# Outer products of a linear attention with the heads innermost

**Trace summary.** The page is one execution under the profiler, slowest core; times in us unless marked ns, Lnnn a source line. Parts: engine busy times, 40 slices in busy tenths (PEclk is TensorE's granted clock), DMA queues, the critical chain, the costliest instruction groups (busy, mean ns, idle before and its releaser), DMA issues. The chain is left out here.

```text
span 2395.6 us, 39270 instructions
## 1 busy us (share of the span) xinstructions
PE 2098.3 (88%) x13282; PEld 1217.3 (51%) x13282; DVE 1504.1 (63%) x4621; ACT 1388.9 (58%) x2655; POOL 464.5 (19%) x687
## 2 busy tenths in 40 slices
PE   2599999996998999999934399999999799999997
PEld 1234333332776767676722143333333477777775
DVE  5688888891248778877886578888876122333331
ACT  2277778774555666665622167777757455555552
POOL 1032323222003211221122122223222100000000
PEclk9599999996999999999976569999969799999998
DMA  2313031202000000000000212121200200000001
GB/s 76 49 22 52 14 51 16 40 1 71 1 1 1 1 1 1 2 1 1 1 0 0 41 31 38 26 41 24 41 14 2 71 1 1 1 0 0 0 0 36
DMA packets 35847, 46.05 MB, mean 19 GB/s; under 512 B 7330, under 2 KB 26324, under 8 KB 35668
## 3 DMA queue, kind: packets, MB, share of 16 engines
q1 hardware_dynamic: 34448, 43.09, 9.6%
q10 hardware_dynamic: 1220, 0.68, 0.1%
HBM read 12.29 MB, written 2.10 MB: 6 GB/s over the span
## 5 line engine op out<-in xcount | busy, mean ns | idle before, releaser
L495 ACT ACTIVATE f_pt<-ps 128x512 f32<-128x512 f32 (+3 forms) x1536 | 658.9, 501 | 304.3 <-PE ps L448 295.6
L538 DVE CUSTOM_DVE_ANT_0 f_junk<-ps,sb_mask 128x256 bf16<-128x256 f32 (+3 forms) x1024 | 451.1, 486 | 121.8 <-PE ps L419 118.4
L933 ACT ACTIVATE f_experts_h<-ps,sb_fcols 128x512 f32<-128x512 f32 x512 | 334.5, 687 | 274.1 <-PE ps L831 270.5
L917 PE MATMUL ps<-f_w,f_experts_h 128*128 128x128 f32 x4096 | 490.0, 279 | 0.0
L917 PEld LDWEIGHTS ps<-f_w,f_experts_h 128*128 128x128 f32 x4096 | 479.9, 195 | 17.5 <-issue 13.2
L448 PE MATMUL ps<-f_qt,f_ka 32*128 32x512 f32 (+3 forms) x1536 | 453.4, 458 | 32.9 <-ACT f_pt L495 30.8
L831 PE MATMUL ps<-sb_ft,f_w 128*128 (+1 forms) x1024 | 467.3, 601 | 4.3 <-issue 2.2
L419 PE MATMUL ps<-f_ka,f_qs 32*128 32x512 f32 (+3 forms) x1536 | 354.7, 470 | 70.6 <-DMA f_ka<-f_raw 39.9
L1158 DVE SCALAR_TENSOR_TENSOR f_experts_acc<-ps,f_experts_shares,f_experts_acc 128x128 f32<-128x128 f32 x512 | 144.0, 344 | 382.7 <-PE ps L917 382.7
L462 PE MATMUL ps<-f_pt,f_va 128*9 128x512 f32 (+3 forms) x3072 | 350.2, 531 | 0.1
L544 DVE TENSOR_REDUCE f_partial<-ps 128x2 f32<-128x1024 f32 x256 | 309.5, 1219 | 31.0 <-PE ps L419 29.1
(11 more groups left out here) (136 smaller groups left out, 1805.2 us busy)
## 6 DMA issues: line engine op xcount, KB each, us to landing
f_qs<-f_hi SPq DMA_DIRECT2D x256, 32.0 KB
f_ka<-f_hi SPq DMA_DIRECT2D x256, 32.0 KB
f_w<-in_L_ffn_w SPq DMA_DIRECT2D x32, 256.0 KB, 5.4
f_xt<-sb_ft SPq DMA_DIRECT2D x8, 512.0 KB, 2.9
f_qs<-f_raw SPq DMA_DIRECT2D x128, 32.0 KB
f_ka<-f_raw SPq DMA_DIRECT2D x128, 32.0 KB
sb_x<-in_L_attn_q_x SPq DMA_DIRECT2D x4, 512.0 KB, 7.5
out_dram<-sb_x SPq DMA_DIRECT2D x1, 2048.0 KB, 8.7
```

The source lines that it names most:

```text
L495: nc.scalar.activation(pt[:, slot(n, it.x), head_of(it, a), 0:width], bank(bank_at(it, a), width), ACT.Exp, scale=SCALE).then_inc(bank_don ...
L538: last = nc.vector.tensor_tensor_reduce(junk[:, it.du % 2, a, 0:width], ps[:, at + a * BANK:at + a * BANK + width], mask[:, BANK - width:B ...
L917: last = nc.tensor.matmul(ps[:, col:col + P], h1[:, (k - 1) % 2, c, t * P:(t + 1) * P], w2s[:, k - 1, c, :], start=c == 0, stop=c == FC - 1)
L933: nc.scalar.activation(h1[:, k % 2, c, :], bank(c), ACT.Gelu_apprx_tanh, bias=fcols[:, k * FC + c:k * FC + c + 1]).then_inc(s["gelu"], 1)
```

**Timings so far.**

| What | Value |
|---|---|
| Time, median of three | 2392.85 us |
| Profiled execution: time, span | 2397.32 us, 2395.6 us |
| PE (TensorE) busy | 2098.3 us, 88% |
| DVE (VectorE) busy | 1504.1 us, 63% |
| ACT (ScalarE) busy | 1388.9 us, 58% |
| POOL (GpSimd) busy | 464.5 us, 19% |
| 1140 to 1200 us: PE, DVE, POOL busy | 57.91, 48.39, 9.53 us |
| 1200 to 1260 us: PE, DVE, POOL busy | 22.66, 50.52, 16.62 us |

**Reference program.**

```python
fq = jax.nn.elu(q) + 1.0
fk = jax.nn.elu(k) + 1.0
kv = jnp.einsum('bhnd,bhne->bnde', fk, v)      # summed over the heads h
qkv = jnp.einsum('bhnd,bnde->bhne', fq, kv)
k_sum = fk.sum(axis=1)
qk = jnp.einsum('bhnd,bnd->bhn', fq, k_sum)
attn = qkv / (qk[..., None] + 1e-06)
```

**Change tried.**

`pr1` is laid out as features of k, entries of v, heads, where it was heads, features of k, entries of v. GpSimd writes it in a row in both. Its two inputs keep their layout: before, its innermost loop read one feature of k again and again and nine entries of v in a row; now it steps over the heads, 8 elements at a time through `feat` and 9 at a time through `vx`. VectorE's sum over the heads reads 16 neighbouring elements where it stepped by 72. Nothing else differs.

```diff
--- before.py
+++ after.py
@@ -734,7 +734,7 @@
                 z, zt = own("z", [P, 4, D]), own("zt", [P, BANK])
                 qk, low, feat = (own(n, [P, 4, 2 * D]) for n in ("qk", "low", "feat"))
                 vx = own("vx", [P, 4, H, VW])
-                pr1, pr2 = own("pr1", [P, 2, H, HD, VW]), own("pr2", [P, H, VW, HD])
+                pr1, pr2 = own("pr1", [P, 2, HD, VW, H]), own("pr2", [P, H, VW, HD])
                 kv, res, den = own("kv", [P, HD, VW]), own("res", [P, H, VW]), own("den", [P, H])
                 os_, ot, z2, ht = own("os", [P, 4, D]), own("ot", [P, BANK]), own("z2", [P, 4, D]), own("ht", [P, BANK])
                 h2, ys, zx = own("h2", [P, FC, BANK]), own("y", [P, 4, D]), own("zx", [P, 4, D])
@@ -1053,7 +1053,7 @@
                         k = m * 4 + t
                         done(dve, "outer", k)
                         nc.vector.tensor_reduce(kv[:, :, :].rearrange("p d e -> p (d e)"),
-                                                pr1[:, t % 2, :, :, :].rearrange("p h d e -> p (d e) h"), AX.X, ALU.add).then_inc(s["kv_summed"], 1)
+                                                pr1[:, t % 2, :, :, :].rearrange("p d e h -> p (d e) h"), AX.X, ALU.add).then_inc(s["kv_summed"], 1)
                         done(dve, "kv_summed", k)
                         fq = feat[:, t, 0:D].rearrange("p (h a d) -> p h a d", a=1, d=HD)
                         kvt = kv[:, :, :].rearrange("p (a d) e -> p a e d", a=1)
@@ -1178,10 +1178,10 @@
                                 m = n - BB
                                 done(pool, "featured", m)
                                 done(pool, "kv_summed", m * 4 + t - 2)
-                                fk = feat[:, t, D:2 * D].rearrange("p (h d a) -> p h d a", h=H, a=1)
-                                v = vx[:, t, :, :].rearrange("p h (a e) -> p h a e", a=1)
-                                nc.gpsimd.tensor_tensor(pr1[:, t % 2, :, :, :], fk.to_broadcast([P, H, HD, VW]),
-                                                        v.to_broadcast([P, H, HD, VW]), ALU.mult).then_inc(s["outer"], 1)
+                                fk = feat[:, t, D:2 * D].rearrange("p (h d a) -> p d a h", h=H, a=1)
+                                v = vx[:, t, :, :].rearrange("p h (a e) -> p a e h", a=1)
+                                nc.gpsimd.tensor_tensor(pr1[:, t % 2, :, :, :], fk.to_broadcast([P, HD, VW, H]),
+                                                        v.to_broadcast([P, HD, VW, H]), ALU.mult).then_inc(s["outer"], 1)
                             if A in on and t == 1:
                                 m = n - A
                                 done(pool, "norm0", m)
```

**After the run.** New time over old: 1.0131, so slower.

The kernel after takes 2420.03 us, the median of four runs (2410.87 to 2437.04), against 2390.11 us of the kernel before in the same comparison; the ratio is 1.0131 with a 95% interval of 1.0068 to 1.0194. It is 30 us slower, and by the lower end of the interval still 16 us.

The account below looks back on a forecast made before the run. TensorE was taken to set the pace beside the experts, VectorE behind the last ones. About 20 us won by the sum was to cancel against VectorE's waits for GpSimd's longer product, giving 2393 us, range 2371 to 2416.

Parts of the forecast that it names:

- What bounds the stage: Linear attention: TensorE sets the pace beside the experts, waiting for VectorE 1.95 and 2.50 us a step; VectorE behind the last.
- What the sum gains: VectorE's sum over heads, read in a row: 0.88 us off each of 32 tiles, 28 us at most, about 20 us counted.
- the discount for one sum in four: One sum in four gains nothing, as the multiply behind it waits for GpSimd's element-wise pair anyway; three give 2.6 us a step.
- What the product costs: GpSimd's product with stepping inputs: estimated 3.3 us, between 2.8 and 4.7 us, which is 1.1 us more than before.
- How VectorE pays: VectorE is held behind GpSimd's longer product about twice a step: 2.2 us lost against 2.6 us won.
- the prediction's case of a 4.4 us product: Strides take GpSimd's product to 4.4 us: each step loses 1.8 us, the last 6 us, time 2411 us; slower had chance 0.32.
- the way to the other side: The strongest way for the forecast of no change to fail: the kernel gets slower, 2411 us, through a 4.4 us GpSimd product.
- The last step: First product waited for openly, two later ones collide: loses about 2 us, or 6 us if the product takes 4.4 us.

**Why the prediction was wrong.**

The prediction said 2393 us, no change, with 2371 to 2416 us as its range; the kernel took 2420.03 us, 1.3% more than before. The cause is that GpSimd's product, now reading both inputs with steps of 8 and 9 elements, takes 4.4 us where it took 2.2 us, and some of VectorE's operations on SBUF data that come up meanwhile are held until the running GpSimd instruction ends: the addition to the divisor (L1065), the division (L1071), the last step of a layer norm's moments (L786) and the multiply by q's features (L1060). The sums over heads and features (L1055, L1063) and the reciprocal (L1067) are not. The product alone, with VectorE's sum still stepping, made the kernel 50 us slower (2440.19 us); the sum alone made it 29 us faster (2361.05 us).

- **What bounds the stage: right as far as it was used.** The prediction had TensorE set the pace beside the experts, with about two waits a step for VectorE, and VectorE set it behind them. In the kernel after one such wait, for the normalised tile `zf`, is 5.27 us where it was 1.95 us, and over six steps all of TensorE's direct waits for VectorE rose from 20.6 to 35.3 us: VectorE's delay reaches TensorE.

- **What the sum gains: 0.88 us a tile was right, the discount for one sum in four was near in size but not in its reason.** The sum went from 2234 to 1345 ns, and the prediction counted three of four sums, 2.6 us a step and 20 us in all. With the sum alone changed the kernel gained 29 us (interval 0.9827 to 0.9944, which holds both). VectorE was busy 3.0 us a step less, of the 3.6 us that four sums give. The multiply by q's features behind the second tile's sum was thought to wait for GpSimd's two element-wise operations in any case (2.58 us before). With the sum over earlier, it came ahead of the second of them, L1192, and GpSimd waited, 3.25 us for an operation of 1.27 us. So the next product started just before L1065, which then took 1.88 us instead of 0.67. Who comes first changed, and a wait of the kernel before was not a fixed cost. The prediction also had no term for TensorE's clock: in that run it was 0.99 instead of 0.96 in the first six steps, and TensorE was busy 12.1 us less; whether that belongs to the change or to the runs' scatter stays open.

- **What the product costs: this is the step that failed.** GpSimd's product with stepping inputs was estimated at 3.3 us, between 2.8 us for two inputs read in a row and 4.7 us with VectorE's ratio for steps. It took 4.4 us. That the gain and the cost cancel rested on this number. With both inputs read in a row, and the rest of the kernel after unchanged, it took 2.6 us and the kernel 2363.84 us: the low end, meant as the least, was 0.2 us too high for rows (and its own rate of 2.5 ns for each of 1152 elements gives 2.9 us, not 2.8), and the steps cost 1.7 times as much, close to VectorE's 1.65 (2.235 to 1.353), which the prediction had and then only took as an upper bound. The Trainium skill, "GPSIMD Engine Reference", section "Performance pitfalls for Q7 kernels", gives about 1.9 against 2.9 cycles for each element, half as much again, once the inner step is above 8 bytes. Here the steps are 32 and 36 bytes and this trace shows 1.7 times, 2.6 to 4.4 us, with both inputs stepping. The measurement decides.

- **How VectorE pays: right in kind, counted too low.** The prediction saw that VectorE's division is let in only when GpSimd has ended, and charged a longer product twice in a step. The trace has three such waits in a step. In the sixth of the seven, L1065 takes 4.23 us instead of 0.67, L1071 4.00 instead of 1.90, and L786, which was free before, 2.45 instead of 0.17: the products of tiles 0 and 1 used to be over 2.0 us before it came up, and now still run. These are 7.9 us more, against 3.6 us from four sums and 0.4 us from a shorter wait of the multiply. 4 us are left, and this step grew by 4.0 us, the mean of the seven being 3.8. With two waits, the prediction's case of a 4.4 us product had 1.8 us a step. That case ended at 2411 us and was given as the way to the other side; it is the one that came, and 9 us short of the measured time. So the product's duration alone explains 18 of the 30 us. The rest is in the waits: three in a step, of 7.9 us more together, where two of 2.2 us were counted, less 1.4 us that the sum and the multiply gave beyond the 2.6 us counted.

- **The last step: right in size for that case.** 6 us were predicted with a product of 4.4 us, and it grew by 5.8 us. The first product is waited for openly, 4.83 us instead of 2.68, the multiply takes 5.01 us instead of 2.21, and the next two additions to the divisor (L1065) take 3.00 and 2.69 us instead of 0.66 and 0.65. That is 9.3 us, less 3.5 us from the four sums. The timelines before and after:

```profile
1260.44 2.25 DVE L1055 TENSOR_REDUCE f_experts_kv<-f_experts_pr 128x72 f32<-128x1152 f32 x1 [2.68 <-POOL f_experts_pr L1183]
1262.72 2.21 DVE L1060 TENSOR_TENSOR f_experts_pr<-f_experts_feat,f_experts_kv 128x1152 f32<-128x1152 f32 x1
...
1266.40 0.66 DVE L1065 TENSOR_SCALAR f_experts_den<-f_experts_res 128x16 f32<-128x16 f32 x1
...
1273.61 0.65 DVE L1065 TENSOR_SCALAR f_experts_den<-f_experts_res 128x16 f32<-128x16 f32 x1
```

```profile
1286.84 1.35 DVE L1055 TENSOR_REDUCE f_experts_kv<-f_experts_pr 128x72 f32<-128x1152 f32 x1 [4.83 <-POOL f_experts_pr L1183]
1288.23 5.01 DVE L1060 TENSOR_TENSOR f_experts_pr<-f_experts_feat,f_experts_kv 128x1152 f32<-128x1152 f32 x1
...
1294.70 3.00 DVE L1065 TENSOR_SCALAR f_experts_den<-f_experts_res 128x16 f32<-128x16 f32 x1
...
1303.35 2.69 DVE L1065 TENSOR_SCALAR f_experts_den<-f_experts_res 128x16 f32<-128x16 f32 x1
```

That it is the instruction's length, and not the late data, was shown by cutting each product in two instructions of half the elements: GpSimd needed 8 us more in all, L1065 and L1071 fell to 2.06 us each, and the kernel took 2396.3 us, 24 us less than the kernel after. In the stretch of the linear attention, 29 of the 32.1 us came back. The Trainium skill says the same of the mechanism, in "SBUF — State Buffer", section "Who interferes with whom": whichever of the two engines issues first has the shared pair of ports for its whole instruction, and the other is blocked, not slowed; a sum (`tensor_reduce`) never takes part. The trace agrees: the two sums, L1055 and L1063, keep 1.35 us beside a running product, L1065 takes 4.23 us where it takes 0.17 with nothing beside it, and GpSimd's L1192 waits in its turn when VectorE's multiply is first (3.24 us for 1.27 us).

Which of the two stepping inputs costs more is open, and so is how much of the gain of the runs with a quick sum and a short product runs through TensorE's clock (0.99 in both, 0.96 before).

**What to carry to other kernels.**

Here the layout that let one engine read in a row moved the steps to the inputs of the engine that writes it. Price the stepped side with a measured ratio of stepped to row (here 1.7 for GpSimd, 1.65 for VectorE) rather than with a hopeful middle. Where VectorE and GpSimd share data in SBUF, count every VectorE operation of a kind that the trace shows held (here the multiplies of two SBUF inputs and the small operations with a constant, not the sums or the reciprocal) and that can fall into a GpSimd instruction, the smallest too, and charge it the rest of that instruction. Count again with the new durations, as the order in which the two engines come changes. If a long GpSimd instruction can't be avoided, cutting it in two gave most of the time back here (24 of 30 us), and if both inputs can be stored with the heads innermost, the row-wise sum is a gain, as the run with inputs in a row suggests, without what it would cost to store them so.

**What the runs showed of the hardware.**

- An operation of 16 elements for each partition (L1065, 0.17 us free) took 4.23 us beside a GpSimd instruction of 4.4 us, while the sum over heads of 1152 elements (L1055) took 1340 to 1353 ns in all 32 tiles, beside a running product or not.
- GpSimd's multiply of 1152 elements took 2.2 us with one input repeated and the other in runs of nine, 2.6 us with both in a row, and 4.4 us with both stepping; cut in halves of 576 elements, the shortest half took 2.2 us, so two halves need the 4.4 us of the whole.
- The scatter of one kernel goes with TensorE's granted clock: the four runs of the kernel after took 2410.87, 2417.56, 2422.51 and 2437.04 us at mean granted clocks of 0.919, 0.915, 0.913 and 0.904, a spread of 26 us, nearly as large as the effect. Sizes of single experiments are therefore read from the trace where they can be, and from medians only to some 10 us.
